# A new order of work on five queues of an RWKV block, and two results moved to the other PSUM bank pair

## The chip, the cores and the metric

The kernel runs on one core of a Trainium2 chip. Its time is the device time of one execution in microseconds (us), and times are compared by their medians. The engines are called PE (TensorE), ACT (ScalarE), DVE (VectorE), POOL (GpSimd) and SP (SyncE, which only issues DMAs).

## The reference

One layer of an RWKV-6 kind on x of 32 sequences x 128 tokens x 512 channels, in float32, with 32 heads of 16 channels:

```python
xn = _ln(x, ln1_w, ln1_b)
sx = _token_shift(xn, state[:, i1])
xxx = jnp.tanh((xn + sx * maa_x) @ maa_w1).reshape(b, l, 5, 1, EXTRA_MAA)
xxx = jnp.matmul(xxx, maa_w2).reshape(b, l, 5, E)
x5 = xn[:, :, None] + sx[:, :, None] * (maa_stack + xxx)
w = jnp.exp(-jnp.exp(time_decay + jnp.tanh(x5[:, :, 1] @ decay_w1) @ decay_w2))
r, k, v = x5[:, :, 3] @ Wr.T, x5[:, :, 0] @ Wk.T, x5[:, :, 2] @ Wv.T     # reshaped to heads
g = jax.nn.silu(x5[:, :, 4] @ Wg.T)
def step(s, rkvw):
    r_t, k_t, v_t, w_t = rkvw
    a = k_t[:, :, :, None] * v_t[:, :, None, :]
    out = jnp.einsum('bhk,bhkd->bhd', r_t, u * a + s)
    return (a + w_t[:, :, :, None] * s, out)
# att: outs of the scan over tokens, normalised by head (gn)
x = x + att * g @ Wo.T
xk, xr = xn2 + sx2 * ffn_maa_k, xn2 + sx2 * ffn_maa_r                    # of a second _ln and shift
x = x + sigmoid(xr @ ffn_Wr.T) * (square(relu(xk @ ffn_Wk.T)) @ ffn_Wv.T)
```

## The kernel before

The 32 sequences are worked in 16 blocks of two (NB = 2). A software pipeline runs over steps -2 to 17; each step works on several blocks at once, each piece of work having a name and a lag in blocks, its entry in AHEAD. In step i the scan of block i is done, with the mixes and the projections k, r, v, g of block i+1, the first layer norm of block i+2, and the group norm, output projection and feed-forward of blocks i-1 and i-2.

Nothing is scheduled when the kernel runs. For each engine a list written out by hand gives the names in the order in which its queue issues them: PE_ORDER, ACT_ORDER, DVE_ORDER, POOL_ORDER and SP_ORDER for the steps in the middle, and PE_EDGE, ACT_EDGE and so on for steps -1, 0 (DVE, POOL and SP only), 15 (LAST) and 16. A name on one engine waits by semaphores for what it needs of the others; each engine works strictly through its list. The middle orders hold for 15 steps on PE and ACT (0 to 14), for 14 on DVE and POOL (1 to 14).

What the names are, with the line of their main instruction:

- The scan, in 8 units a block (4 channel groups x 2 sequences). `A0` to `A7`: 64 small matmuls each, of the levels within a chunk (L1144, L1151) into the one bank `at_ps`. `E0` to `E7`: ACT's copy of it to SBUF (L974). `V0` to `V7`: the read-out, 16 matmuls on the states (L1201, L1205), which do not need `E`, and 32 on the copied levels (L1214), which do. `An` needs `E(n-1)` done, `Vn` needs `En`, and `En` needs `V(n-1)` done.
- `hs_0`, `hs_1` (L1332): sums over heads, into all four banks of `pairs`; DVE takes them out with v (L796 to L802), and POOL adds the lagged terms (`hs` and `bon`, L558 to L568).
- `kt0`, `kt1` (PE L1164, ACT L1032) and `kv0`, `kv1` (PE L1175, DVE L823 and L827): the state that the first half of a sequence hands to the second. `dec0`, `dec1` (ACT L1038) scale the incoming state by the decay; the second operation of `kv` waits for it.
- `chain0`, `chain0b`, `chain0c` (and 1): decay products on DVE (L649 to L731), of sequence 0 or 1 of the block; `rch0`, `rch0b` (and 1) the same for r on POOL. The semaphore `kchain` counts the steps of the chain. `kt1` and `A4` need all of `chain1`, `hs_1` its first part. The masks `M0` to `M7` of SP are DMAs that lay r out for `A0` to `A7`, 8 each, and need `rch`.
- `mixV`, `mixW`, `mixK`, `mixR`, `mixG`: the five mixed inputs. PE makes them singly or in pairs (`mixWV`, `mixKR`, L1266; `mixG`, L1299), DVE takes them out of PSUM (L778), POOL adds xn (L544, L548).
- `k`, `r`, `v`, `g` (L1223, L1234), `z` and `decay` (L1305, L1311), `wo` and `wv` and `rr` (L1242), `kk` (L1223); `.0` and `.1` are halves. `yT`, `xT`, `x2T` are turns by transposes (L1250), `vt` the turn of v (L1338), `h` the first product of the mixes (L1287, L1292).
- `gn_sum` to `gn_scale`, `ln1_stats`, `ln1` (DVE L743), `ln2_stats`, `ln2`: the norms. `att0`, `att1`, `attb0`, `attb1`, `aT0`, `aT1`: the scan's result, added up (DVE L818) and turned (PE L1186, ACT L1050). `xr` is DVE's L871.

PSUM: `pairs` is two pairs of banks, bank 0 and bank 1 in BANK. Each named product takes one of them, `hs` both. `readers_before` walks PE's order and makes each product wait for the reader of the product that last had its pair:

```python
for name_, step_, other in reversed(turns[:n]):
    if other == which:
        ...
            out.append((mix_ready, blk.count(5, turn_no(name_, blk) + 1)))
```

A product's own waits all stand ahead of its first matmul; in `mixKR` and `mixWV` those of both halves do.

Two of the stages that the lists name, on DVE:

```python
elif name in ("kv0", "kv1"):
    ve.wait_ge(kv_done, a.count(2, b + 1))
    ve.tensor_tensor(t, t, headall...)          # L823
    ve.wait_ge(kvm_ready, a.count(2, b + 1))
    ve.wait_ge(decayed, a.count(2, b + 1))
    ve.tensor_tensor(kvs[b][:, :], ...)         # L827
```

Of the kernel before, what the change touches and what calls it, by code (L numbers as in the profile page):

```python
# [53 lines left out]
BANK = {"mixW": 0,  # L54
 "mixV": 1,
 "wv": 1,
 "vt_1": 1,
 "v": 1,
 "mixK": 1,
 "mixR": 0,  # L60
 "z": 1,
# [36 lines left out]
    "kt0": 0, "kt1": 0, "kv0": 0, "kv1": 0, "F0": 1, "F1": 0, "dec0": 0, "dec1": 0, "attb1": -1, "attb0": 0, "aT1": -1, "aT0": 0}  # L98


PE_ORDER = ["kt0", "V7", "hs_0", "kv0", "A0", "mixWV", "aT1", "V0", "wv.0", "wv.1", "A1", "vt_1", "V1", "hs_1", "A2", "V2",
 "v.0", "v.1", "A3", "mixKR", "kt1", "V3", "z", "kv1", "k.0", "yT", "k.1", "decay", "A4", "mixG", "aT0", "r.0",
 "xT", "r.1", "A5", "V4", "wo.0", "wo.1", "g.0", "A6", "V5", "x2T", "g.1", "h", "A7", "V6", "vt_0", "kk.0",
 "kk.1", "rr.0", "rr.1"]
ACT_ORDER = ["kt0", "dec0", "E0", "att1", "E1", "vtm1", "E2", "gn_square", "gn_std", "v", "E3", "kt1", "z", "yT", "dec1",
 "k", "decay", "xT", "E4", "r", "E5", "E6", "x2T", "g", "h", "att0", "E7", "vtm0", "kk", "rr"]
DVE_ORDER = ["attb1", "hs_0", "kv0", "mixV", "mixW", "gn_sum", "chain1", "wv", "chain1b", "hs_1", "gn_var", "chain1c",
 "mixK", "gn_rec", "attb0", "ln1_stats", "mixR", "kv1", "ln1", "mixG", "xT", "wo", "ln2_stats", "ln2", "chain0",
 "x2T", "g", "xr", "chain0b", "chain0c"]
POOL_ORDER = ["hs_0", "bon0", "mixV", "gn_sub", "hs_1", "rch1", "rch1b", "mixW", "wv", "mixK", "gn_scale", "ln1_stats", "yT",  # L110
 "mixR", "mixG", "bon1", "ln2_stats", "rch0", "rch0b"]
SP_ORDER = ["x", "S0", "M1", "F1", "M2", "M3", "out", "x2", "S1", "M4", "M5", "F0", "M6", "M7", "M0"]


LAST = NBLK - 1
# [1 line left out]
        "ln2", "x2T", "kk", "rr", "wv")  # L117
POST = ("gn_sum", "xr", "gn_sub", "gn_square", "gn_var", "gn_std", "gn_rec", "gn_scale", "yT", "wo", "ln2_stats",
        "ln2", "x2T", "kk", "rr", "wv")
PE_EDGE = {-1: ["mixKW", "mixR", "k.0", "k.1", "z", "decay", "r.0", "mixV", "r.1", "mixG", "v.0", "v.1", "g.0", "xT", "g.1",  # L120
      "h", "vt_0"],
    LAST: ["kt0", "V7", "kv0", "hs_0", "aT1", "A0", "wv.0", "vt_1", "wv.1", "A1", "V0", "V1", "hs_1", "A2", "A3", "kt1",
      "V2", "kv1", "yT", "V3", "A4", "aT0", "wo.0", "A5", "V4", "yT@0", "wo.1", "A6", "V5", "wo@0", "x2T", "V6",
      "x2T@0", "A7", "V7+", "kk.0", "aT1+", "kk.1", "kk@0", "rr.0", "yT@1", "rr.1", "rr@0"],
    LAST + 1: ["wo@1", "wv.0", "x2T@1", "wv.1", "kk@1", "wv@0", "rr@1", "wv@1"]}
ACT_EDGE = {-1: ["k", "z", "decay", "r", "v", "xT", "g", "h", "vtm0"],
    LAST: ["kt0", "dec0", "E0", "att1", "vtm1", "gn_square", "E1", "gn_std", "E2", "kt1", "dec1", "E3", "yT", "E4",
      "att0", "gn_square@0", "gn_std@0", "E5", "yT@0", "E6", "x2T", "E7", "x2T@0", "att1+", "gn_square@1", "kk",
      "gn_std@1", "kk@0", "yT@1", "rr@0", "rr"],
    LAST + 1: ["x2T@1", "kk@1", "rr@1"]}  # L130
DVE_EDGE = {-1: ["mixK", "mixW", "mixR", "ln1_stats", "ln1", "mixV", "mixG", "chain0", "chain0b", "chain0c", "xT", "g"],
    0: ["hs_0", "kv0", "chain1", "mixV", "mixW", "hs_1", "chain1b", "chain1c", "mixK", "mixR", "ln1_stats", "attb0",
      "ln1", "kv1", "mixG", "xT", "chain0", "chain0b", "chain0c", "g"],
    LAST: ["attb1", "kv0", "hs_0", "gn_sum", "chain1", "wv", "gn_var", "chain1b", "gn_rec", "chain1c", "hs_1", "kv1",
      "attb0", "gn_sum@0", "gn_var@0", "gn_rec@0", "wo", "ln2_stats", "ln2", "wo@0", "ln2_stats@0", "ln2@0", "x2T",
      "attb1+", "xr", "x2T@0", "gn_sum@1", "gn_var@1", "gn_rec@1"],
    LAST + 1: ["wo@1", "ln2_stats@1", "ln2@1", "x2T@1", "wv", "wv@0", "wv@1"]}
POOL_EDGE = {-1: ["mixK", "mixW", "ln1_stats", "mixR", "mixV", "mixG", "rch0", "rch0b"],
    0: ["hs_0", "bon0", "mixV", "rch1", "rch1b", "hs_1", "mixW", "bon1", "mixK", "ln1_stats", "mixR", "mixG", "rch0",
      "rch0b"],  # L140
    LAST: ["hs_0", "bon0", "rch1", "gn_sub", "rch1b", "wv", "gn_scale", "hs_1", "yT", "gn_sub@0", "gn_scale@0", "yT@0",
      "bon1", "ln2_stats", "ln2_stats@0", "gn_sub@1", "gn_scale@1", "yT@1"],
    LAST + 1: ["ln2_stats@1", "wv"]}
SP_EDGE = {-1: ["F0", "x", "S0+", "M0"],
    0: ["M1", "x", "F1", "M2", "M3", "out", "x2", "S1", "M4", "M5", "F0", "M6", "M7", "M0"],
    LAST: ["S0", "M1", "F1", "x2@0", "x2@1", "M2", "M3", "M4", "out", "x2", "S1", "M5", "M6", "M7"],
    LAST + 1: ["out", "out@0", "out@1"]}
# [28 lines left out]
def build(nc, A):  # L176
    ctx = ExitStack()
    with ctx:
# [158 lines left out]
        for step_ in range(-2, NBLK + 2):  # L337
            table_ = BANK_FIRST if step_ == -1 else BANK_LAST if step_ >= LAST else BANK
            for item_ in PE_EDGE.get(step_, PE_ORDER if step_ < LAST else []):
                if "@" in item_ or "+" in item_ or item_.endswith(".1"):  # L340
# [45 lines left out]
        def _(sp):  # L386
# [35 lines left out]
            def step(i, at_):  # L422
                for name in SP_EDGE.get(i, SP_ORDER if i < LAST else []):
                    if "@" in name:
# [53 lines left out]
        def _(gp):  # L478
# [139 lines left out]
            def step(i, at_):  # L618
                for name in POOL_EDGE.get(i, POOL_ORDER if i < LAST else []):
                    if "@" in name:  # L620
                        tail(name[:-2], int(name[-1]))
                    elif ran(name, i):
                        stage(name, i, at_)
# [4 lines left out]
        def _(ve):  # L628
# [314 lines left out]
        def _(ac):  # L943
# [178 lines left out]
        def _(pe):  # L1122
# [367 lines left out]
```

## Time and profile before

| | |
|---|---|
| three runs | 1506.95, 1514.07, 1514.45 us |
| median | 1514.07 us |
| the profiled execution | 1514.45 us, span 1512.7 us |
| PE, DVE, POOL, ACT busy | 95%, 60%, 40%, 34% of the span |
| one step in the middle | some 90 us |

The span is the time from the first to the last instruction of the profile; the 1.8 us beside it lie around them. Busy is the time in which an engine had an instruction in execution. In the timelines below a row is one or more instructions of the same line in a row: start, length, engine, line, operation, result from operands, shape and count, and in brackets how long the engine had been idle before them and what ended that.

### The profile page before, as it was taken

To read this page: it belongs to the slowest core of one execution; us is meant where nothing else is said; L and a number is where in the kernel's file an instruction comes from. 1 tells how busy PE (TensorE), PEld (TensorE's weight loads), DVE (VectorE), ACT (ScalarE), POOL (GpSimd) and SP (SyncE) were. 2 spreads that over 40 slices of the span, in tenths; PEclk is the share of its full clock that TensorE was granted. 3 is DMA by queue.
4 is the path that set the end of the run, shared out by engine and by line. 5 is a ranking of instruction groups with operands and counts; after the bars stand their busy time and mean duration, and the time that the engine had idled before them with its cause. 6 is when DMAs were issued, how large, how long until landed. Compare 5 with 4: busy or idle time off the path is not lost.

```text
span 1512.7 us, 52040 instructions
## 1 busy us (share of the span) xinstructions
PE 1443.9 (95%) x22980; PEld 1074.9 (71%) x22980; DVE 910.2 (60%) x1990; ACT 517.4 (34%) x910; POOL 599.2 (40%) x528
## 2 busy tenths in 40 slices
PE   8988999999999999999999999999999999999888
PEld 7867776757778676876767778576776757777464
DVE  3667557565676656657574676657657565665542
ACT  1323423424333333423433332333423424332332
POOL 3343515225262432615235262443615226262421
PEclk9999999999999999999999999999999999999899
DMA  8011102011010111102011110111102011010110
GB/s 309 6 42 49 42 12 69 18 40 54 28 55 15 41 54 37 55 12 70 18 41 54 28 55 14 41 55 38 55 19 63 18 40 54 14 55 15 56 33 28
DMA packets 56449, 68.13 MB, mean 45 GB/s; under 512 B 23264, under 2 KB 40032, under 8 KB 55200
## 3 DMA queue, kind: packets, MB, share of 16 engines
q1 hardware_dynamic: 56224, 64.79, 13.9%
q8 instruction: 182, 2.98, 0.8%
q14 instruction: 43, 0.35, 0.1%
HBM read 43.75 MB, written 8.39 MB: 34 GB/s over the span
## 4 chain that ended last, share of the span: by engine, by line
PE 84%; DVE 8%; SPq 3%; issue 2%; ACT 1%; DMA 1%; POOL 1%; DVEq 0%; ACTq 0%; POOLq 0%
PE pairs L1223 32%; PE pairs L1242 20%; PE at_ps L1151 4%; PE pairs L1234 4%; PE at_ps L1144 3%; SPq L406 3%; DVE x L778 3%; PE pairs L1250 3%; PE pairs L1266 3%; PE att_ps L1214 2%; PE pairs L1287 2%; PE pairs L1332 1%; PE pairs L1305 1%; PE pairs L1311 1%; PE pairs L1299 1%
## 5 line engine op out<-in xcount | busy, mean ns | idle before, releaser
L1223 PE MATMUL pairs<-x,wts 128*128 128x256 f32 x1760 | 397.0, 380 | 1.0 <-DVE lag L802 0.5
L1223 PEld LDWEIGHTS pairs<-x,wts 128*128 128x128 f32 x1760 | 328.4, 190 | 51.1 <-issue 7.0
L974 ACT ACTIVATE at<-at_ps 128x512 f32<-128x512 f32 x128 | 76.4, 597 | 386.1 <-PE at_ps L1151 193.5
L548 POOL TENSOR_TENSOR x<-x,xnT 128x1024 f32<-128x1024 f32 (+1 forms) x79 | 158.4, 2005 | 65.3 <-DVE x L778 65.3
L778 DVE SCALAR_TENSOR_TENSOR x<-pairs,vecs,sx 128x256 f32<-128x256 f32 x316 | 129.0, 474 | 87.0 <-PE pairs L1266 76.9
L558 POOL TENSOR_TENSOR bonv<-bonv,lag 128x256 f32<-128x256 f32 x32 | 27.1, 848 | 226.7 <-DVE lag L798 226.7
L1151 PE MATMUL at_ps<-rm,kc 128*16 128x128 f32 (+1 forms) x2048 | 112.8, 278 | 3.3 <-issue 3.3
L1223 PE MATMUL pairs<-yT,wts 128*128 128x256 f32 x512 | 113.8, 380 | 1.3 <-DVE gT L809 1.3
L1242 PE MATMUL pairs<-wts,cen 128*128 128x512 f32 x240 | 108.9, 606 | 4.5 <-DVE x L778 4.5
L1242 PE MATMUL pairs<-wts,yT 128*128 128x512 f32 x240 | 107.1, 599 | 1.6 <-POOL yT L585 1.6
L1223 PEld LDWEIGHTS pairs<-yT,wts 128*128 128x128 f32 x512 | 95.9, 190 | 14.2 <-DVE gT L809 1.5
L1242 PE MATMUL pairs<-wts,sx 128*128 128x512 f32 x240 | 105.6, 592 | 0.0
L1144 PEld LDWEIGHTS at_ps<-rm,kc 128*8 128x8 f32 (+5 forms) x6144 | 67.6, 97 | 53.0 <-issue 34.8
L818 DVE TENSOR_TENSOR bonv<-att_ps,bonv 128x512 f32<-128x512 f32 x32 | 21.2, 663 | 126.9 <-PE att_ps L1214 126.9
L490 POOL TENSOR_TENSOR rstd<-mv,consts 128x2 f32<-128x2 f32 x31 | 6.0, 195 | 230.9 <-DVE mv L739 230.9
L1144 PE MATMUL at_ps<-rm,kc 128*8 128x32 f32 (+5 forms) x6144 | 84.4, 196 | 11.9 <-DMA rm<-rst 10.0
L846 DVE TENSOR_TENSOR x<-pairs,x 128x1024 f32<-128x1024 f32 x15 | 18.4, 1225 | 115.3 <-PE pairs L1242 115.3
L1242 PEld LDWEIGHTS pairs<-wts,cen 128*128 128x128 f32 x240 | 44.9, 192 | 57.6 <-issue 51.1
L1242 PEld LDWEIGHTS pairs<-wts,yT 128*128 128x128 f32 x240 | 44.3, 190 | 52.8 <-issue 51.5
L1151 PEld LDWEIGHTS at_ps<-rm,kc 128*16 128x16 f32 (+1 forms) x2048 | 77.9, 104 | 4.8 <-issue 4.4
L1242 PEld LDWEIGHTS pairs<-wts,sx 128*128 128x128 f32 x240 | 45.4, 190 | 50.5 <-issue 49.7
L1214 PE MATMUL att_ps<-at,vtm 64*32 64x64 f32 x4096 | 59.7, 224 | 9.6 <-ACT at L974 8.3
(197 smaller groups left out, 2626.1 us busy)
## 6 DMA issues: line engine op xcount, KB each, us to landing
rm<-rst SPq DMA_DIRECT2D x1024, 12.0 KB
xu<-in_x SPq DMA_DIRECT2D x16, 512.0 KB, 3.9
wts<-in_wts SPq DMA_DIRECT2D x8, 1024.0 KB, 14.5
kvs<-in_s SPq DMA_DIRECT2D x32, 256.0 KB, 2.9
s<-in_s SPq DMA_DIRECT2D x32, 256.0 KB, 3.9
x<-in_x SPq DMA_DIRECT2D x15, 512.0 KB, 5.1
out<-sx SPq DMA_DIRECT2D x15, 512.0 KB, 3.0
prev<-in_prev SPq DMA_DIRECT2D x32, 4.0 KB, 3.8
```

The lines of the kernel that those rows point to most:

```text
L406: sp.dma_start(rm[p][S * h:S * (h + 1), h, :], rst[S * h:S * (h + 1), b, g, R16C:R64A])\
L548: gp.tensor_tensor(t, t, old, ALU.add).then_inc(x5_ready, 1)
L778: last = ve.scalar_tensor_tensor(seqs(mixed(name, a), g), ps[:, :, g * L:(g + 1) * L], vecs[:, vec, g:g + 1], seqs(sx, g), ALU.add, ALU.mult)
L974: ac.activation(at[:, :, :], at_ps[:, :].rearrange("p (h t) -> p h t", h=HG), ACT.Copy)\
L1144: pe.matmul(out[32 * quad:32 * quad + m, :, col:col + 4], kc4[b][:, g, hi - m:hi], rm[p][:, :, cr:cr + 4], start=True, stop=True)
L1151: last = pe.matmul(out[64 * c + lo:64 * c + lo + m, :, 16 * s:16 * s + 16], kc16[b][:, g, first:first + m], rm[p][:, :, cr:cr + 16], start ...
L1214: last = pe.matmul(o[to:to + 32, c, quad, :], vtm[b][rows_, first:first + 32], at[rows_, h, :], start=False, stop=(g == G - 1), skip_group ...
L1223: last = pe.matmul(ps[:, g // 2, TB * (g % 2):TB * (g % 2 + 1)], wts[:, m, k, g * P:(g + 1) * P], source[:, k, :], start=(k == 0), stop=(k ...
L1234: last = pe.matmul(ps[:, 0, TB * g:TB * (g + 1)], wts[:, WK, k, g * P:(g + 1) * P], source[:, k, :], start=(k == 0 and g == 0), stop=(k == ...
L1242: last = pe.matmul(ps[:, b, :], source[:, k, b * L:(b + 1) * L], wts[:, m, k, :], start=(k == 0), stop=(k == G - 1))
L1250: last = pe.transpose(ps[:, g // 2, n:n + L], source(g, b), ident[:, :])
L1266: last = pe.matmul(bank(name, i)[:, b, g * L:(g + 1) * L], maa2[b][lo:lo + MAA, g * P:(g + 1) * P], h1[lo:lo + MAA, b * L:(b + 1) * L], st ...
```

## The change

It changes tables only. No instruction is added or taken out, apart from the order and the waits that follow from it. `vt_1` and `v` move from bank 1 to bank 0. The orders of PE, ACT, DVE and POOL are written anew; SP's order in the middle stays, and its order in step -1 changes. The main moves:

- PE: `V7` ahead of `kt0`, `A0` ahead of `kv0`, `V3` ahead of `kt1`, `V4` ahead of `A5`; `V5` and `A6` ahead of `g.0`, with `V5` first.
- ACT: `gn_square` ahead of `E2`, `dec1` ahead of `yT`, `E4` ahead of `xT`.
- DVE: `ln1_stats` ahead of `hs_1`, `chain1b` and `gn_rec` behind it, `kv1` ahead of `mixR`, `mixG` ahead of `ln1`, `chain0` ahead of `xT`, `chain0b` ahead of `xr`.
- POOL: `mixW` ahead of `rch1`, `wv` ahead of `rch1b`, `bon1` ahead of `mixK`, `ln1_stats` and `mixR` ahead of `yT`, `rch0` ahead of `ln2_stats`.
- The edges: in step -1 `z` between the halves of `k`; in step 0 DVE's mixes ahead of `chain1`; in step 15 `V0` ahead of `wv.1`, `kt1` and `V2` ahead of `A3` on PE, and on DVE `kv0` first and `gn_var`, `wv`, `hs_1` ahead of `chain1b`.

```diff
- "vt_1": 1,
- "v": 1,
+ "vt_1": 0,
+ "v": 0,
...
-PE_ORDER = ["kt0", "V7", "hs_0", "kv0", "A0", "mixWV", "aT1", "V0", "wv.0", "wv.1", "A1", "vt_1", "V1", "hs_1", "A2", "V2",
- "v.0", "v.1", "A3", "mixKR", "kt1", "V3", "z", "kv1", "k.0", "yT", "k.1", "decay", "A4", "mixG", "aT0", "r.0",
- "xT", "r.1", "A5", "V4", "wo.0", "wo.1", "g.0", "A6", "V5", "x2T", "g.1", "h", "A7", "V6", "vt_0", "kk.0",
+PE_ORDER = ["V7", "kt0", "hs_0", "A0", "kv0", "mixWV", "aT1", "V0", "wv.0", "wv.1", "A1", "vt_1", "V1", "hs_1", "A2", "V2",
+ "v.0", "v.1", "A3", "mixKR", "V3", "kt1", "z", "kv1", "k.0", "yT", "k.1", "decay", "A4", "mixG", "aT0", "r.0",
+ "xT", "r.1", "V4", "A5", "wo.0", "wo.1", "V5", "A6", "g.0", "x2T", "g.1", "h", "A7", "V6", "vt_0", "kk.0",
  "kk.1", "rr.0", "rr.1"]
-ACT_ORDER = ["kt0", "dec0", "E0", "att1", "E1", "vtm1", "E2", "gn_square", "gn_std", "v", "E3", "kt1", "z", "yT", "dec1",
- "k", "decay", "xT", "E4", "r", "E5", "E6", "x2T", "g", "h", "att0", "E7", "vtm0", "kk", "rr"]
-DVE_ORDER = ["attb1", "hs_0", "kv0", "mixV", "mixW", "gn_sum", "chain1", "wv", "chain1b", "hs_1", "gn_var", "chain1c",
- "mixK", "gn_rec", "attb0", "ln1_stats", "mixR", "kv1", "ln1", "mixG", "xT", "wo", "ln2_stats", "ln2", "chain0",
- "x2T", "g", "xr", "chain0b", "chain0c"]
-POOL_ORDER = ["hs_0", "bon0", "mixV", "gn_sub", "hs_1", "rch1", "rch1b", "mixW", "wv", "mixK", "gn_scale", "ln1_stats", "yT",
- "mixR", "mixG", "bon1", "ln2_stats", "rch0", "rch0b"]
+ACT_ORDER = ["kt0", "dec0", "E0", "att1", "E1", "vtm1", "gn_square", "E2", "gn_std", "v", "E3", "kt1", "z", "dec1", "yT",
+ "k", "decay", "E4", "xT", "r", "E5", "E6", "x2T", "g", "h", "att0", "E7", "vtm0", "kk", "rr"]
+DVE_ORDER = ["attb1", "hs_0", "kv0", "mixV", "mixW", "gn_sum", "chain1", "wv", "ln1_stats", "hs_1", "gn_var", "chain1b",
+ "gn_rec", "chain1c", "mixK", "kv1", "mixR", "attb0", "mixG", "ln1", "chain0", "xT", "wo", "ln2_stats", "ln2",
+ "x2T", "g", "chain0b", "xr", "chain0c"]
+POOL_ORDER = ["hs_0", "bon0", "mixV", "gn_sub", "hs_1", "mixW", "rch1", "wv", "rch1b", "bon1", "mixK", "gn_scale",
+ "ln1_stats", "mixR", "yT", "mixG", "rch0", "ln2_stats", "rch0b"]
...
     LAST: ["kt0", "V7", "kv0", "hs_0", "aT1", "A0", "wv.0", "vt_1", "wv.1", "A1", "V0", "V1", "hs_1", "A2", "A3", "kt1",
-      "V2", "kv1", "yT", "V3", ...
+    LAST: ["kt0", "V7", "kv0", "hs_0", "aT1", "A0", "wv.0", "vt_1", "V0", "wv.1", "A1", "V1", "hs_1", "A2", "kt1", "V2",
+      "A3", "kv1", "yT", "V3", ...
...
-    LAST: ["attb1", "kv0", "hs_0", "gn_sum", "chain1", "wv", "gn_var", "chain1b", "gn_rec", "chain1c", "hs_1", "kv1",
+    LAST: ["kv0", "attb1", "hs_0", "gn_sum", "chain1", "gn_var", "wv", "hs_1", "chain1b", "gn_rec", "chain1c", "kv1",
```

## Rows read from the trace of the kernel before

**Rows 1.** The page: its span, and the busy time of each engine.

```profile
span 1512.7 us, 52040 instructions
...
PE 1443.9 (95%) x22980; PEld 1074.9 (71%) x22980; DVE 910.2 (60%) x1990; ACT 517.4 (34%) x910; POOL 599.2 (40%) x528
```

**Rows 2.** Stretch of one step: length, PE busy (count), granted clock, DMA share, GB/s.

```profile
772.30:862.20 89.90, 88.11 (x1426) 1.00 0.14 41
```

**Rows 3.** Two of PE's 16 rows of waits, steps 1 to 14: us, times, longest.

```profile
PE pairs L1305 <- DVE x L778: 6.1, 14, 0.4
...
PE pairs L1266 <- issue: 3.8, 4, 2.0
```

**Rows 4.** Timeline of PE in the step from 772.3 us.

```profile
776.35 1.17 PE L1266 MATMUL pairs<-h,maa 32*128 32x128 f32 x32 [0.30 <-DVE lag L802]
...
778.23 0.32 PE L1201 MATMUL att_ps<-rst,s 128*32 128x64 f32 x8
...
778.59 0.46 PE L1214 MATMUL att_ps<-at,vtm 64*32 64x64 f32 x32
779.32 7.13 PE L1242 MATMUL pairs<-wts,cen 128*128 128x512 f32 x16 [0.27 <-DVE x L778]
...
787.77 0.66 PE L1338 MATMUL pairs<-ident,vT 128*128 128x128 f32 x4 [0.15 <-DVE sx L878]
...
799.61 0.57 PE L1144 MATMUL at_ps<-rm,kc 128*4 128x32 f32 x46
...
800.80 1.17 PE L1266 MATMUL pairs<-h,maa 32*128 32x128 f32 x32
...
808.76 1.04 PE L1250 MATMUL pairs<-ident,cen 128*128 128x128 f32 x8
...
815.44 1.16 PE L1299 MATMUL pairs<-hg,maag 32*128 32x128 f32 x16
...
820.48 1.04 PE L1250 MATMUL pairs<-ident,xu 128*128 128x128 f32 x8
...
824.90 0.57 PE L1144 MATMUL at_ps<-rm,kc 128*4 128x32 f32 x46
...
826.29 0.46 PE L1214 MATMUL att_ps<-at,vtm 64*32 64x64 f32 x32
826.68 7.13 PE L1242 MATMUL pairs<-wts,yT 128*128 128x512 f32 x16
```

**Rows 5.** Timeline of ACT in the same step.

```profile
802.59 0.59 ACT L1032 ACTIVATE maag<-kv_ps 64x512 f32<-64x512 f32 x1 [1.11 <-PE kv_ps L1164]
803.20 1.28 ACT L993 ACT_TABLE_LOAD   x1
804.88 0.28 ACT L993 ACTIVATE zt<-pairs 128x128 f32<-128x128 f32 x1 [0.39 <-PE pairs L1305]
...
811.65 1.27 ACT L1038 ACTIVATE kvs<-kvs,du 128x128 f32<-128x128 f32 x4
```

**Rows 6.** Timeline of DVE in the same step.

```profile
802.02 1.66 DVE L778 SCALAR_TENSOR_TENSOR x<-pairs,vecs,sx 128x256 f32<-128x256 f32 x4 [3.58 <-PE pairs L1266]
...
806.08 1.63 DVE L778 SCALAR_TENSOR_TENSOR x<-pairs,vecs,sx 128x256 f32<-128x256 f32 x4
...
813.03 0.69 DVE L827 TENSOR_TENSOR kvs<-kv_ps,kvs 128x512 f32<-128x512 f32 x1 [4.72 <-ACT kvs L1038]
813.64 3.18 DVE L743 TENSOR_SCALAR xu<-xu,mv,rstd 128x512 f32<-128x512 f32 x2
```

**Rows 7.** Timeline of POOL in the same step: the add of mixG.

```profile
818.47 2.17 POOL L548 TENSOR_TENSOR x<-x,xnT 128x1024 f32<-128x1024 f32 x1 [1.93 <-DVE x L778]
```

**Rows 8.** L743 in the whole execution: ns least/median/most.

```profile
L743 DVE TENSOR_SCALAR xu<-xu,mv,rstd x32: 535/866/2404, 10.1 to 1269.2; 128x512 f32<-128x512 f32 x32
```

**Rows 9.** Timeline of PE in the last block.

```profile
1429.20 0.82 PE L1144 MATMUL at_ps<-rm,kc 128*4 128x32 f32 x48 [3.70 <-DMA rm<-rst]
```

**Rows 10.** Timeline of DVE in the last block: the last operation of chain1.

```profile
1428.60 0.61 DVE L731 COPY k<-kT 128x64 f32<-128x64 f32 x1
```

More of the change, by code:

```diff
@@ L119 @@
         "ln2", "x2T", "kk", "rr", "wv")
-PE_EDGE = {-1: ["mixKW", "mixR", "k.0", "k.1", "z", "decay", "r.0", "mixV", "r.1", "mixG", "v.0", "v.1", "g.0", "xT", "g.1",
+PE_EDGE = {-1: ["mixKW", "mixR", "k.0", "z", "k.1", "decay", "r.0", "mixV", "r.1", "mixG", "v.0", "v.1", "g.0", "xT", "g.1",
       "h", "vt_0"],
-    LAST: ["kt0", "V7", "kv0", "hs_0", "aT1", "A0", "wv.0", "vt_1", "wv.1", "A1", "V0", "V1", "hs_1", "A2", "A3", "kt1",
-      "V2", "kv1", "yT", "V3", "A4", "aT0", "wo.0", "A5", "V4", "yT@0", "wo.1", "A6", "V5", "wo@0", "x2T", "V6",
-      "x2T@0", "A7", "V7+", "kk.0", "aT1+", "kk.1", "kk@0", "rr.0", "yT@1", "rr.1", "rr@0"],
+    LAST: ["kt0", "V7", "kv0", "hs_0", "aT1", "A0", "wv.0", "vt_1", "V0", "wv.1", "A1", "V1", "hs_1", "A2", "kt1", "V2",
+      "A3", "kv1", "yT", "V3", "A4", "aT0", "wo.0", "V4", "A5", "yT@0", "wo.1", "A6", "V5", "wo@0", "x2T", "V6",
+      "A7", "x2T@0", "V7+", "kk.0", "aT1+", "kk.1", "kk@0", "rr.0", "yT@1", "rr.1", "rr@0"],
@@ L125 @@
     LAST + 1: ["wo@1", "wv.0", "x2T@1", "wv.1", "kk@1", "wv@0", "rr@1", "wv@1"]}
[L126 to L129, printed above, removed]
+ACT_EDGE = {-1: ["z", "k", "decay", "r", "v", "xT", "g", "h", "vtm0"],
+    LAST: ["kt0", "dec0", "E0", "att1", "vtm1", "gn_square", "E1", "gn_std", "E2", "kt1", "E3", "yT", "dec1", "E4",
+      "att0", "gn_square@0", "gn_std@0", "E5", "yT@0", "E6", "x2T", "x2T@0", "E7", "att1+", "gn_square@1", "kk",
+      "gn_std@1", "yT@1", "kk@0", "rr@0", "rr"],
@@ L130 @@
     LAST + 1: ["x2T@1", "kk@1", "rr@1"]}
 DVE_EDGE = {-1: ["mixK", "mixW", "mixR", "ln1_stats", "ln1", "mixV", "mixG", "chain0", "chain0b", "chain0c", "xT", "g"],
-    0: ["hs_0", "kv0", "chain1", "mixV", "mixW", "hs_1", "chain1b", "chain1c", "mixK", "mixR", "ln1_stats", "attb0",
-      "ln1", "kv1", "mixG", "xT", "chain0", "chain0b", "chain0c", "g"],
-    LAST: ["attb1", "kv0", "hs_0", "gn_sum", "chain1", "wv", "gn_var", "chain1b", "gn_rec", "chain1c", "hs_1", "kv1",
+    0: ["hs_0", "kv0", "mixV", "mixW", "chain1", "hs_1", "chain1b", "chain1c", "mixK", "mixR", "kv1", "attb0",
+      "ln1_stats", "ln1", "mixG", "xT", "chain0", "chain0b", "chain0c", "g"],
@@ L137 @@
     LAST + 1: ["wo@1", "ln2_stats@1", "ln2@1", "x2T@1", "wv", "wv@0", "wv@1"]}
-POOL_EDGE = {-1: ["mixK", "mixW", "ln1_stats", "mixR", "mixV", "mixG", "rch0", "rch0b"],
-    0: ["hs_0", "bon0", "mixV", "rch1", "rch1b", "hs_1", "mixW", "bon1", "mixK", "ln1_stats", "mixR", "mixG", "rch0",
+POOL_EDGE = {-1: ["mixK", "mixW", "mixR", "ln1_stats", "mixV", "mixG", "rch0", "rch0b"],
+    0: ["hs_0", "bon0", "mixV", "mixW", "rch1", "hs_1", "bon1", "rch1b", "mixK", "mixR", "ln1_stats", "mixG", "rch0",
       "rch0b"],
-    LAST: ["hs_0", "bon0", "rch1", "gn_sub", "rch1b", "wv", "gn_scale", "hs_1", "yT", "gn_sub@0", "gn_scale@0", "yT@0",
-      "bon1", "ln2_stats", "ln2_stats@0", "gn_sub@1", "gn_scale@1", "yT@1"],
+    LAST: ["hs_0", "bon0", "gn_sub", "rch1", "hs_1", "bon1", "rch1b", "gn_scale", "wv", "yT", "gn_sub@0", "gn_scale@0",
+      "yT@0", "ln2_stats", "ln2_stats@0", "gn_sub@1", "gn_scale@1", "yT@1"],
     LAST + 1: ["ln2_stats@1", "wv"]}
-SP_EDGE = {-1: ["F0", "x", "S0+", "M0"],
+SP_EDGE = {-1: ["x", "F0", "M0", "S0+"],
     0: ["M1", "x", "F1", "M2", "M3", "out", "x2", "S1", "M4", "M5", "F0", "M6", "M7", "M0"],
```

## The prediction, made before the changed kernel was run

> **What bounds the kernel now.** I read the page first, for the share of each engine. The reader is to see that TensorE (PE) is busy 1443.9 us of 1512.7 us and no other engine over 60% [rows 1]. Then the stretch table: one whole step, two sequences' worth of work, takes 89.9 us from one `kt0` to the next, with PE busy 88.11 us at the full granted clock, 1.00 [rows 2]. So the 14 steps 1 to 14 are one dense PE queue, and an order of work can win only the holes in it. The list of PE's waits over these steps prices the holes: the largest is `z`, 6.1 us in all for DVE's mix evictions [rows 3]. All rows of that list that name a producer add up to some 26 us, 1.7% of the time: the most that any order could win there.
>
> Last I read PE's queue in order of time through one step, to see which name starts when, and beside it ACT, DVE and POOL at the places where the new order moves something. I go by the step from 772.3 to 862.2. The question at each place is: does PE now arrive before the data?
>
> **Head of the step** (`V7` ahead of `kt0`, `A0` ahead of `kv0`). `V7` is done 0.53 us sooner, DVE takes `attb1` sooner and is free when `hs_0` lands. From there DVE sets the pace: eviction of `hs_0`, the two operations of `kv0`, `mixV`; PE shows that as waits of 0.30 us before `mixWV` and 0.27 us before `wv` [rows 4]. The head gains about 0.12 us; bounds 0 and 0.57, the two waits whole.
>
> **`vt_1` and `v` to bank 0.** `vt_1` was in the bank of `wv` and waited 0.15 us for its eviction [rows 4]. In bank 0 it follows `mixW`, evicted long before: 0.15 us gained. `hs_1` needs both banks, so it still waits for `wv`'s eviction, which is over by then. `v` follows `hs_1` in either bank. `mixKR` waits for `v`'s eviction, as before, since its waits stand in front of both halves. Nothing else changes.
>
> **`V4` ahead of `A5`, `V5` ahead of `A6`.** This one is about PE alone. `A3`, followed by something else than a read-out, takes 799.61 to 800.80 = 1.19 us. A read-out takes 0.36 us to its last kind of matmul (778.23 to 778.59) and 0.39 us from there (826.29 to 826.68), 0.75 us. Apart they would be 1.94 us. But `A5` directly followed by `V4` takes 824.90 to 826.68 = 1.78 us, because the read-out's first matmuls run inside the tail of `A5`; `A6` with `V5` reads the same [rows 4]. In the new order the read-out comes first, and its last matmuls are followed by the levels. Twice 0.16 us is lost: +0.32 us a step. Bounds: 0, if the levels start inside the read-out's tail as well, and 0.5 us. The Trainium skill (TensorEngine Tiling (Array Packing), Key Properties) says that changing the tiling mode, not the tile, drains the engine. By it the pair costs one more change in the new order; it puts a sign on the term and no number, and the trace's 1.78 against 1.94 us agrees with the sign.
>
> **`kv1` ahead of `mixR` on DVE, `dec1` ahead of `yT` on ACT, `V3` ahead of `kt1` on PE.** PE's `yT` goes to bank 0, so it needs `mixR` evicted. Before, DVE evicted `mixR` from 806.08 for 1.63 us, to 807.71, and PE came to `yT` at 808.76 [rows 4, 6]: 1.05 us of slack. Now `kv1` is in front of it, and its second operation needs `dec1` from ACT. Before, it stood 4.72 us waiting for that, from 808.3 to 813.03, with nothing urgent behind it [rows 6]. ACT's new chain is: `kt1` on PE ends 0.8 us later, at about 803.25, as `V3` is ahead of it. The copy of 0.59 us ends at about 803.95, then the table load of 1.28 us to 805.25, `z` 0.28 us, and `dec1` 1.27 us [rows 5], to 806.85. Then kvs 0.69 us on DVE and `mixR` 1.63 us with 0.1 us between each: 809.3. PE wants `yT` at 808.76. A wait of 0.55 to 0.6 us appears where there was none, and as everything after it is dense it is never given back: +0.6 us. Bounds 0 (if the table load hides elsewhere) and 1.3 us (a longer `chain1c` ahead of all of this).
>
> **`mixG` ahead of `ln1` on DVE.** This is the second place. Before, `ln1` ran from 813.64 to 816.8, ahead of `mixG`, and PE took `xT` at 820.48 [rows 4, 6]. Now DVE is to evict `mixG` first, and PE makes that only at 815.44 plus 1.16 us. DVE is done with it at 818.3 (1.63 us as for `mixR`); `ln1` follows. Undisturbed it takes twice 0.54 us, to 819.4, and is hidden. But POOL's add of `mixG`, 2.17 us, starts at the same moment (818.47) [rows 7], and `ln1` beside POOL took 3.18 us for the two [rows 6]; one such operation takes 535 ns at the least, 866 in the median and 2404 at the longest [rows 8]. With 3.18 us it ends at 821.5, 1.0 us late. I take 0.3 us, as the first of the two can start before POOL does; bounds 0 and 1.0. The Trainium skill (SBUF — State Buffer, on the shared port pair) says that whichever of such a DVE operation and a GpSimd one starts first holds the pair for its whole instruction. By it the second half of `ln1` waits for the end of the add, 820.6, and ends near 821.1, 0.6 us late. The spread of 535 to 2404 ns agrees with it.
>
> **`chain1b` behind `hs_1`, `ln1_stats` ahead of it, `bon1` and `rch` forward, `chain0` ahead of `xT`, `chain0b` ahead of `xr`.** DVE loses its slack ahead of `mixK`: it stood idle for 3.58 us before it [rows 6] and now has `chain1b` more to do, some 3 us by an estimate from the small operations of these rows, less the 1 us or so by which `hs_1` is evicted sooner. `z` already waits 0.4 us for `mixK` [rows 3], so anything late there goes straight to PE. I take 0, bound +1.0 us. The earlier eviction of `hs_1` meets `v` just in time either way. `chain0` has 10 us and more until its readers. The `xr` that comes later is still 3 us ahead of `rr`. SP's order in the loop is the same.
>
> **A step** is then -0.12 - 0.15 + 0.32 + 0.6 + 0.3 = +0.95 us, times 14 = +13.3 us.
>
> **Last block (step 15).** There `kt1` is moved ahead of `V2` and `A3`. It covers the 3.70 us that `A3` waited for its DMA [rows 9], if the chain it needs is done. But on DVE `wv` and the eviction of `hs_1` now go ahead of `chain1b`, which had been over, with `chain1c`, at 1429.2 (1428.60 and 0.61 us) [rows 10]; `hs_1` on PE needs `wv` evicted, which needs `gn_var` done, which needs a square on ACT. I estimate 5 us for these, so the chain ends at some 1434, and `kt1`, with `V2` and `A3` behind it, starts 3 us later than it did; later holes may take up some of it. +3 us, bounds -2 and +6. At the start `k.1` behind `z` covers under 1 us; I leave it out.
>
> **Sum.** The profiled execution took 1514.45 us (span 1512.7), which is 0.4 us over the median. 1514.45 + 13.3 + 3 = 1530.75; against the median 1530.4. I predict 1530.5 us, +1.1%. What a measurement of this kernel can tell from no change is about 0.5%, 7.5 us, since its three times lie 7.5 us apart.
>
> **Rivals.**
> - *The two new waits don't come* (ACT's table load and POOL's add miss them). A step is then -0.27 + 0.32 = +0.05 us, the whole 1514.45 + 0.7 + 3 = 1518: the same. For it: both terms are under 1 us, at the end of chains of four or five operations. Against it: the `yT` chain has no part that varies, each of its terms is a row. Chance 0.25.
> - *DVE comes late to `mixK`.* With 1 us a step before `z` added to the forecast, 1530.75 + 14 = 1545. For it: small DVE operations that take 0.16 us on an idle POOL take 0.8 us beside it, and POOL now has no pause there. Chance 0.15.
> - *Faster: PE's holes for "issue" close.* In steps 1 to 14 PE stood some 13 us for no producer, as the 3.8 us before the mixes show [rows 3], in holes of up to 2 us. They follow runs of hundreds of small matmuls; the new order breaks `A5 V4` and `A6 V5` differently and adds `kt0` and `kv0` elsewhere. If all of them went and the new waits stayed away, 1518 - 13 = 1505. It decides from about 11 of the 13 us. Against it: the count of small matmuls is the same, and nearly all runs of them stay whole. Chance 0.13.
> - The forecast, 0.47, with 1522 to 1538 as its own range.
>
> Slower by over 0.5%: 0.47 + 0.15 = 0.62; within: 0.25; faster: 0.13. The range, 1509 to 1546, takes in the second rival's end and most of the first.
>
> **What would show it.** A wait of PE before `yT` (L1250 on `cen`) for DVE's L778, 0.5 us, in every step; one before `xT` (L1250 on `xu`) for DVE's L743; none before L1338 for L878; `V4` to `wo` 1.94 us instead of 1.78; steps of 90.9 instead of 89.9 us; in the last block `kt1` (L1164) waiting for DVE's L731. The prediction is wrong if `yT` shows no wait, which would mean `dec1` was done sooner than I think, or if `z` waits over 0.8 us.

## The result and the profile after

The changed kernel takes 1586.05 us (median of 4 runs, 1582.46 to 1586.55), against 1512.77 us for the kernel before, measured beside it: a ratio of 1.0487, 95% interval 1.0454 to 1.0520. It is 4.9% slower. I had forecast slower, but 1.1%, and the measured time lies far above the range. Its profiled execution took 1589.06 us with a span of 1587.3 us, 74.6 us over the span of before [rows 1].

The stretches, cut at PE's `V7` or `kt0` as each order begins, say where: steps 2 to 13 take 1143.4 us (231.1 to 1374.5) instead of 1090.0 (227.0 to 1317.0), 53.4 us more; step 14 takes 94.5 instead of 88.5; from the last `kt0` to the end it is 118.3 instead of 107.2; what lies ahead of step 2 adds 4 us. Three of the steps of the changed kernel, as its stretch table has them (columns as in [rows 2]):

```profile
425.50:518.90 93.40, 88.93 (x1441) 1.00 0.13 39
805.20:900.00 94.80, 90.19 (x1432) 0.98 0.13 38
326.50:425.50 99.00, 92.70 (x1435) 0.95 0.12 37
```

The reader is to see two things. Even the shortest step is 93.4 us, 3.5 us over the step of [rows 2]. And nine of the twelve have a lower granted clock, 0.95 to 0.98, with PE busy longer for the same matmuls. The waits of PE of the changed kernel, in steps 1 to 13 (columns as in [rows 3]), name the holes:

```profile
PE kv_ps L1164 <- DVE k L731: 21.0, 12, 2.2
PE pairs L1305 <- DVE x L778: 11.2, 13, 0.9
PE pairs L1250 <- DVE xu L743: 7.5, 13, 0.6
```

The first is new and is the largest: `kt1` waits for the end of `chain1c`, 1.75 us in the mean. The second is `z`, at 0.9 us instead of 0.4 [rows 3]. The third is `xT` waiting for `ln1`, as forecast. `yT` has no row. One step of PE in order of time, at the place that answers to 801.9 to 808.8 of before:

```profile
834.15 0.46 PE L1214 MATMUL att_ps<-at,vtm 64*32 64x64 f32 x32
836.58 0.66 PE L1164 MATMUL kv_ps<-ident,k 128*128 128x128 f32 x4 [1.97 <-DVE k L731]
838.14 1.23 PE L1305 MATMUL pairs<-x,dec 128*64 128x128 f32 x16 [0.91 <-DVE x L778]
839.30 0.65 PE L1175 MATMUL kv_ps<-vtm,maag 64*32 64x32 f32 x32
839.89 4.93 PE L1234 MATMUL pairs<-x,wts 128*128 128x256 f32 x16
...
857.12 1.06 PE L1250 MATMUL pairs<-ident,xu 128*128 128x128 f32 x8 [0.58 <-DVE xu L743]
```

Two holes, 1.97 and 0.91 us, and then `kv1` and `k.0` are slow: `kv1` takes 0.65 us, 0.46 in the kernel before, and 16 matmuls of `k.0` take 4.93 us, 3.72 before. The granted clock fell from its upper level, 2.4 GHz, to the lower, 1.2 GHz, at about 839 us, and was back at 843, during `k.0`, as the stretch table around it shows:

```profile
836.00:839.00 3.00, 1.51 (x20) 0.99 0.26 86
839.00:843.00 4.00, 4.00 (x47) 0.58 0.09 24
843.00:846.00 3.00, 3.00 (x20) 1.00 0.06 17
```

Now DVE ahead of it, the timeline of `chain1b` (L683 to L703) in the changed kernel, and POOL's at the same time:

```profile
824.71 0.62 DVE L683 TENSOR_TENSOR t<-t 128x128 f32<-128x128 f32 x1
825.26 2.39 DVE L685 TENSOR_TENSOR kT<-kT,t 128x256 f32<-128x256 f32 x1
827.68 0.78 DVE L688 COPY kc<-kT 128x384 f32<-128x384 f32 x1
828.38 0.84 DVE L691 TENSOR_TENSOR cu<-t 128x32 f32<-128x32 f32 x1
829.14 2.39 DVE L692 TENSOR_TENSOR cu<-t 128x32 f32<-128x32 f32 x1
...
832.93 0.55 DVE L703 TENSOR_TENSOR kT<-kc,t 128x384 f32<-128x384 f32 x1
```

```profile
825.14 2.22 POOL L548 TENSOR_TENSOR x<-x,xnT 128x1024 f32<-128x1024 f32 x1
827.33 0.92 POOL L500 TENSOR_TENSOR rT<-rT,t 128x256 f32<-128x256 f32 x1
828.32 0.83 POOL L506 TENSOR_TENSOR rst<-rT,consts 128x384 f32<-128x384 f32 x1
829.11 2.35 POOL L591 TENSOR_TENSOR sx<-sx,x 128x1024 f32<-128x1024 f32 x1
```

The same operations in the kernel before, beside a POOL that stood idle from 788.5:

```profile
788.60 0.42 DVE L685 TENSOR_TENSOR kT<-kT,t 128x256 f32<-128x256 f32 x1
...
789.46 0.21 DVE L692 TENSOR_TENSOR cu<-t 128x32 f32<-128x32 f32 x1
...
790.37 0.55 DVE L703 TENSOR_TENSOR kT<-kc,t 128x384 f32<-128x384 f32 x1
```

An operation of 0.21 us takes 2.39, and ends at 831.53, 0.07 us after POOL's add of `wv`; the other one of 2.39 us ends at 827.65, 0.29 us after POOL's add of `mixW`. `chain1b` takes 8.8 us instead of 3.3 (787.63 to 790.92 before). Some 4.2 of the 5.5 us are these two operations; most of the rest is small ones beside POOL's shorter operations, as L691, 0.84 us instead of 0.21. `chain1c` follows, ends at 836.5, and `kt1` starts at once. The Trainium skill (SBUF — State Buffer, Who interferes with whom) says that a two-input tensor operation of DVE with both inputs in SBUF contends with a GpSimd instruction that reads SBUF, and that the one that comes second is fully blocked, not slowed in part. The trace agrees, 2.39 us against 0.21. I had drawn on the same rule for `ln1` and not for `chain1b`.

### The profile page after: what moved, and what is told of

The parts are those of the page before. It is cut to its first block, busy times and chain, and to the rows that moved or that the text cites. A ratio compares the mean times of both kernels' runs of the same rounds, so it can differ in the third digit from the quotient of the medians.

```text
span 1587.3 us, 52041 instructions
## 1 busy us (share of the span) xinstructions
PE 1477.1 (93%) x22980; PEld 1088.7 (69%) x22980; DVE 960.4 (61%) x1990; ACT 518.7 (33%) x910; POOL 609.2 (38%) x528
## 4 chain that ended last, share of the span: by engine, by line
PE 72%; DVE 23%; issue 2%; ACT 1%; SPq 1%; POOL 1%; DMA 0%; DVEq 0%; ACTq 0%; POOLq 0%
PE pairs L1223 21%; PE pairs L1242 20%; PE pairs L1234 4%; DVE x L778 4%; PE at_ps L1151 3%; PE pairs L1250 3%; PE at_ps L1144 3%; DVE xu L743 2%; DVE kT L685 2%; PE att_ps L1214 2%; DVE cu L692 2%; PE pairs L1332 2%; PE pairs L1287 2%; PE pairs L1305 1%; PE pairs L1266 1%
## 5 line engine op out<-in xcount | busy, mean ns | idle before, releaser
L500 POOL TENSOR_TENSOR rT<-rT,t 128x256 f32<-128x256 f32 x32 | 38.0, 1189 | 146.2 <-DVE lag L665 146.2
L649 DVE SCALAR_TENSOR_TENSOR lag<-rT,vecs,kT 128x128 f32<-128x128 f32 x128 | 42.5, 394 | 83.5 <-ACT rT L965 83.5
L517 POOL TENSOR_TENSOR rT<-rT,cu 128x384 f32<-128x384 f32 x32 | 31.8, 994 | 154.3 <-DVE cu L696 154.3
```

Source lines behind the costliest of these rows:

```text
L500: gp.tensor_tensor(leaf[:, :, 2:4], leaf[:, :, 2:4], t2[:, :].rearrange("p (f q) -> p f q", q=2)[:, :, 0:1] .broadcast_to([P, G * 32, 2]), ...
L517: gp.tensor_tensor(sub[:, :, 1:4, :], sub[:, :, 1:4, :], cu[:, :, 0:3].unsqueeze(3).broadcast_to([P, G * 8, 3, 4]), ALU.mult)\
L649: last = ve.scalar_tensor_tensor(lag[:, g, 0:L], rb[:, g, :], vecs[:, FAAAA, g:g + 1], kb[:, g, :], ALU.mult, ALU.mult)
```

## The experiments

Each kernel ran beside the kernel before on the same chip; a ratio is that of the medians to the kernel before, with its 95% interval. Theory A: the move of `chain1b` behind `hs_1` costs what it does because POOL's long adds of `mixW` and `wv` were moved to just then. Its rivals: the place in DVE's order alone, or the other edits together.

**Two ways to part the chain from POOL's adds.** The first moves the chain back:

```diff
-DVE_ORDER = [... "wv", "ln1_stats", "hs_1", "gn_var", "chain1b", "gn_rec", ...
+DVE_ORDER = [... "wv", "chain1b", "hs_1", "gn_var", "ln1_stats", "gn_rec", ...
```

> The changed kernel with one swap on DVE: chain1b again ahead of hs_1, ln1_stats behind gn_var. POOL's order stays. Theory A (chain1b is slow in the changed kernel because it now runs beside POOL's add of mixW and of wv, each over 2 us): chain1b takes some 3.3 us instead of 8.7, the waits of PE before kt1 (30.6 us in all) go, z's falls from 0.9 to 0.4, and the steps in which the granted clock fell to 0.98 are gone. The wait before yT that I had forecast should now appear, 0.5 us a step. Total some 1535 to 1545. Theory B (most of the loss is elsewhere: the lost overlap of A5 V4, A6 V5 and the clock): not under 1570.

Measured: 1549.33 us, 1.0250 (1.0224 to 1.0277). In its trace `chain1b` takes 3.3 us again, `kt1` waits in the last block alone, and `z` waits 0.4 us. The second leaves DVE alone and moves POOL's two adds:

```diff
-POOL_ORDER = ["hs_0", "bon0", "mixV", "gn_sub", "hs_1", "mixW", "rch1", "wv", "rch1b", ...
+POOL_ORDER = ["hs_0", "bon0", "mixV", "mixW", "gn_sub", "wv", "hs_1", "rch1", "rch1b", ...
```

> The changed kernel with DVE's order untouched; only POOL's mixW and wv go ahead of hs_1, so that POOL has short operations alone while chain1b runs. Theory A: the same gain as with chain1b moved back, or more: 1530 to 1545, and single operations of L685 and L692 fall from 2.4 us to under 0.9. Rival (chain1b is late because of its place in DVE's order, whatever POOL does): within 10 us of the changed kernel, 1577 or over, with the wait before kt1 still above 1 us.

Measured: 1547.23 us, 1.0235 (1.0215 to 1.0255), 38 us under the changed kernel with not one DVE instruction moved. The timeline of DVE in this kernel:

```profile
807.15 0.96 DVE L685 TENSOR_TENSOR kT<-kT,t 128x256 f32<-128x256 f32 x1
...
809.05 0.21 DVE L692 TENSOR_TENSOR cu<-t 128x32 f32<-128x32 f32 x1
...
810.66 0.55 DVE L703 TENSOR_TENSOR kT<-kc,t 128x384 f32<-128x384 f32 x1
```

`chain1b` now takes 4.6 us in the same place; POOL's shorter operations are still beside it. `kt1` waits only in the last block. The wait at `yT` that I expected, in the first of these two kernels, came out in neither. In its place stands another, of which this is the row in the list of PE's waits (the kernel with POOL's adds moved):

```profile
PE pairs L1234 <- ACT zt L993: 5.1, 14, 0.4
```

**The same pair of moves, put into the kernel before.** First DVE's alone, then POOL's with it:

```diff
-DVE_ORDER = [... "wv", "chain1b", "hs_1", "gn_var", "chain1c", "mixK", ...
+DVE_ORDER = [... "wv", "hs_1", "gn_var", "chain1b", "chain1c", "mixK", ...
```

> The kernel before with chain1b moved behind hs_1 and gn_var on DVE, nothing else. POOL's order is that of before, so rch1b, which waits for the chain, holds mixW and wv back until the chain is nearly over. Theory A (the chain is slow only beside POOL's long adds): chain1b stays under 4.5 us, no single L685 or L692 over 1.0 us; kt1 waits under 0.5 us a step; but POOL's mixW and wv are late and push mixK's add, so k.0 and yT may wait: 1515 to 1540. Rival (the place in DVE's order alone makes chain1b late): kt1 waits over 1.5 us a step, +40 us or more.

Measured: 1529.58 us, 1.0129 (1.0112 to 1.0147). `chain1b` takes 3.2 to 3.8 us in the steps looked at, L685 is 1067 ns at most, and `kt1` does not wait. What costs is `k.0`, held for POOL's half add of `mixK`, 16.2 us in 13 times. The row in this kernel's list of PE's waits, steps 1 to 14:

```profile
PE pairs L1234 <- POOL x L544: 16.2, 13, 1.6
```

```diff
-POOL_ORDER = [... "hs_1", "rch1", "rch1b", "mixW", "wv", "mixK", ...
+POOL_ORDER = [... "hs_1", "mixW", "rch1", "wv", "rch1b", "mixK", ...
```

> As the kernel with chain1b moved behind hs_1 alone, and POOL's mixW ahead of rch1 and wv ahead of rch1b too. Theory A: L685 and L692 go to 2.4 us, chain1b takes over 8 us, kt1, which stands ahead of V3 here, waits 2.5 us or more a step: +50 to +75 us on before, 1560 to 1585. Rival: as the kernel with DVE's move alone, within 10 us.

Measured: 1560.5 us, 1.0340 (1.0324 to 1.0356). The time, at the lower end, and `kt1`'s waits, 35.2 us in 13 times, are as theory A has them. `chain1b` takes 7.8 us, a little less than the 8 expected, and it is not L685 and L692 that are held this time but L683 and L691: which operation meets the add is a matter of tenths of a us. The row in the list of PE's waits, then the timelines of DVE and of POOL in this kernel:

```profile
PE kv_ps L1164 <- DVE k L731: 35.2, 13, 3.1
```

```profile
812.36 1.66 DVE L683 TENSOR_TENSOR t<-t 128x128 f32<-128x128 f32 x1
...
815.72 2.37 DVE L691 TENSOR_TENSOR cu<-t 128x32 f32<-128x32 f32 x1
```

```profile
811.69 2.18 POOL L548 TENSOR_TENSOR x<-x,xnT 128x1024 f32<-128x1024 f32 x1
...
815.55 2.46 POOL L591 TENSOR_TENSOR sx<-sx,x 128x1024 f32<-128x1024 f32 x1
```

L683 ends at 814.02, 0.15 us after the first add, and L691 at 818.09, 0.08 us after the second.

So the place in DVE's order costs 1.3% here and POOL's order beside it 2.1% more. The chain's place is not free either way: where POOL waits for the chain, POOL's adds come late.

**The granted clock.** The hole before `kt1` was filled with idle matmuls, which write what `kt1` overwrites; its wait for the chain was put behind them:

```diff
+                if b == 1 and 0 < at_.off < LAST:
+                    for _ in range(13):
+                        pe.matmul(kv_ps[:, 0:P], ident[:, :], ident[:, :], start=True, stop=True)
                 pe.wait_ge(kchain, at_.count(2 * NK, NK * (b + 1)))
```

> The changed kernel with 13 idle matmuls of 128x128 on the identity in front of kt1's wait, steps 1 to 14, about 1.6 us of work in a hole of 1.4 to 2.1 us; kt1's result is not affected. Theory C (part of the loss is the granted clock, which falls after the hole): the steps at 0.95 to 0.98 go back to 1.00 and the kernel gains 15 to 30 us on the changed one, 1556 to 1571, though it has more work. Rival (the clock falls for another reason, or the fall costs nothing): no gain, or a loss of up to 5 us.

Measured: 1583.49 us, 1.0490 (1.0473 to 1.0506): no gain in time. But the clock is whole, as this kernel's stretch table has it:

```profile
265.20:1309.90 1044.70, 1009.24 (x15965) 1.00 0.13 38
834.50:929.50 95.00, 91.77 (x1461) 1.00 0.14 42
```

The first row is eleven steps from `kt1` to `kt1`, the second one step. Eleven steps of the changed kernel, from its own stretch table:

```profile
231.08:1278.88 1047.80, 992.87 (x15674) 0.98 0.13 38
```

The 13 matmuls took 3.2 us, more than the hole, and what the clock gave they took back. With 8:

> As the kernel with 13 idle matmuls ahead of kt1, but with 8. The 13 took 3.2 us, more than the hole of 2 us, and every step came out at 95.0 us at a granted clock of 1.00. 8 should take 1.95 us and fit the hole. Theory C (the fall of the clock costs 1 to 5 us in most steps of the changed kernel): all steps at 1.00 and 93.6 to 94.2 us long, total 1565 to 1573, 10 to 20 us under the changed kernel. Rival (the fall costs nothing, since PE is behind the chain anyway): 1583 or over.

Measured: 1572.15 us, 1.0398 (1.0373 to 1.0424), some 13 us under the changed kernel by the ratios, 7 to 20 by their intervals, with more work in it. The rival is out: the clock's fall costs time. Of its twelve steps from 266 us on, eleven are at 1.00; the one at 0.97 has a hole of 2.2 us without a producer ahead of `kv0`. Such a hole doesn't always bring the fall: one of 2.3 us ahead of `kv0` at 996.9 us lies in a step at 1.00. Three of them, from its stretch table:

```profile
645.80:740.50 94.70, 91.05 (x1449) 1.00 0.14 39
...
1023.20:1116.60 93.40, 90.53 (x1451) 1.00 0.14 39
...
453.10:552.50 99.40, 93.71 (x1457) 0.97 0.12 35
```

**`ln1` and the last block**, each in the changed kernel:

```diff
-DVE_ORDER = [... "attb0", "mixG", "ln1", "chain0", ...
+DVE_ORDER = [... "attb0", "ln1", "mixG", "chain0", ...
```

> The changed kernel with ln1 again ahead of mixG on DVE. Theory: the wait of 0.58 us before xT (L743) goes in 13 steps, 7.5 us: about 1578 to 1580. Rival: ln1 beside POOL's other adds makes mixG late and the wait comes back there: no change.

Measured: 1583.39 us (1571.55 to 1587.62), 1.0462 (1.0416 to 1.0508). In the trace, which is of the fastest of its four executions, PE's wait for L743 is gone, and in the stretch table a step at clock 1.00 takes 92.7 us:

```profile
793.40:886.10 92.70, 88.66 (x1440) 1.00 0.14 39
```

The time by itself doesn't settle it, as its interval reaches that of the changed kernel. The lists of step 15 as before (four `LAST` entries of the diff, taken back):

> The changed kernel with the four lists of step 15 as they were before. Theory: the stretch from the last kt0 to the end, 118.3 us against 107.2 before, falls back by 9 to 11 us: about 1576. Rival (the last block is longer because it inherits a late state from step 14): falls by under 4 us.

Measured: 1579.17 us, 1.0447 (1.0420 to 1.0474), 6 us less by the ratios, under what I expected, and not clear of the noise, as the intervals overlap. The stretch from the last `kt0` to the end, in the profiled executions, settles it: 108.6 us (1469.1 to 1577.7), 9.7 less than in the changed kernel, where the rival allowed 4. In the changed kernel's last block, by the timeline of PE:

```profile
1501.58 1.12 PE L1164 MATMUL kv_ps<-ident,k 128*128 128x128 f32 x4 [7.48 <-DVE k L731]
```

and with the old lists:

```profile
1494.37 1.11 PE L1164 MATMUL kv_ps<-ident,k 128*128 128x128 f32 x4 [0.61 <-DVE k L731]
```

**Three repairs at once**: POOL's adds moved, `ln1` first, the last block's lists of before.

> The changed kernel with three repairs: POOL's mixW and wv ahead of hs_1, ln1 ahead of mixG on DVE, and the lists of step 15 as before. If the parts add up, it is the run with POOL repaired alone (1547) less 7.5 us for xT and 10 us for the last block: 1527 to 1533, 1.2% over before, of which 5 us are the lost overlap of V4 A5 and V5 A6 and 5 us z's late table load. Rival (a further cost hides behind the chain): over 1540.

Measured: 1526.25 us, 1.0103 (1.0080 to 1.0125), just under the range that I expected. That range took 7.5 and 10 us for the two smaller repairs; by the ratios of their own runs, 4 and 6 us with wide intervals, it would have been some 1537. Its profiled execution is 12.0 us longer than that of before: 2.7 us in steps 2 to 13 (1092.7 us), 4.9 ahead of step 2, 4.4 behind step 13. The small parts below, each put into the kernel before alone, come to 0.36, 0.31 and 0.19%, much of the 1.0% that is left. I made no run with the new lists of steps -1 and 0 alone, so what they cost ahead of step 2 stays open.

**The small parts.** `V4` ahead of `A5` and `V5` ahead of `A6`:

```diff
- "xT", "r.1", "A5", "V4", "wo.0", "wo.1", "g.0", "A6", "V5", ...
+ "xT", "r.1", "V4", "A5", "wo.0", "wo.1", "g.0", "V5", "A6", ...
```

> The kernel before with nothing changed but PE's order V4 ahead of A5 and V5 ahead of A6. Theory: the read-out's first matmuls no longer run inside the tail of the levels, 0.16 us each: +0.32 us a step, 15 steps, +4.8 us, 1516 against 1511 of before. Rival: the levels start inside the read-out's tail as well: no change.

Measured: 1515.33 us, 1.0036 (1.0022 to 1.0050), 5.4 us by the ratio.

```diff
-PE  ... "kt1", "V3", "z"           +PE  ... "V3", "kt1", "z"
-ACT ... "z", "yT", "dec1"          +ACT ... "z", "dec1", "yT"
-DVE ... "mixR", "kv1", "ln1"       +DVE ... "kv1", "mixR", "ln1"
```

> The kernel before with three moves: V3 ahead of kt1 on PE, dec1 ahead of yT on ACT, kv1 ahead of mixR on DVE. What I had forecast: PE waits 0.55 us before yT for mixR, +8 us. What the runs with the chain repaired show instead: 0.37 us before k.0 for ACT's z, whose table load now starts later, in bank 1 which k.0 takes over, and no wait at yT; that would give +5 us and L1234 waiting for L993 14 times.

Measured: 1515.66 us, 1.0031 (1.0017 to 1.0045). There is no wait at `yT`; in one step `mixR`'s eviction ends at 812.69 us and `yT` starts at 812.78. PE's wait for `z`:

```profile
PE pairs L1234 <- ACT zt L993: 5.0, 14, 0.4
```

```diff
- "vt_1": 1,                          + "vt_1": 0,
- "v": 1,                             + "v": 0,
-PE_ORDER = ["kt0", "V7", "hs_0", "kv0", "A0", ...
+PE_ORDER = ["V7", "kt0", "hs_0", "A0", "kv0", ...
```

> The kernel before with what I hold to be the gaining parts alone: vt_1 and v in bank 0, and on PE V7 ahead of kt0 and A0 ahead of kv0. Theory: 0.15 us before vt_1 and 0.12 us at the head of each step are gained, 3.8 us in all: 1507 against 1511. Rival (each of these waits only moves to the next name): no change.

Measured: 1517.96 us, 1.0047 (1.0028 to 1.0066): slower, where both parts should gain. Taken apart:

> The kernel before with vt_1 and v in bank 0 and nothing else. Bank and head together were 0.47% slower, though their profiled steps 2 to 13 were 0.26 us shorter each. If the bank alone is the good part: the wait before L1338 for L878, 0.15 us, is gone and the time is 2 us under before, 1510 against 1512. If it is the bank that costs: 1516 or over.

Measured: 1509.89 us, 0.9992 (0.9978 to 1.0006).

> The kernel before with V7 ahead of kt0 and A0 ahead of kv0 on PE and nothing else. If it is the head that costs, by holes without a producer (issue, up to 2 us) that now fall ahead of kv0: 1516 or over. If not: 1510 to 1512.

Measured: 1515.24 us, 1.0019 (1.0007 to 1.0032). The head costs, 0.2%, a little less than the 1516 us that I had set as the mark. Its list of PE's waits has a row that the kernel before has not:

```profile
PE kv_ps L1175 <- issue: 4.6, 3, 2.1
```

`kv0` now follows `V7`, `kt0`, `hs_0` and `A0`, all of them small matmuls in a row, and three times PE stood there for up to 2.1 us with nothing to wait for. In the kernel before such holes fell elsewhere. All holes without a producer come to 19.3 us here and to 15.1 in the kernel before, but PE's waits that have a producer are 5.2 us shorter here. So the rows do not show that these holes are the cause, and what makes the head cost stays open. Nor do the parts add up: -0.08% and 0.19% make 0.11%, and together they cost 0.47% (0.28 to 0.66). In the profile of the two together, its fastest execution, steps 2 to 13 are 3.2 us shorter than before and what lies ahead of them 2.9 us longer.

## Why the prediction was wrong, point by point

**The bound.** Right as far as it went: one dense PE queue, in which an order can win little. It priced the holes that could close, some 26 us, and set no such bound on those that could open. The time rose by 73 us.

**`chain1b` behind `hs_1`.** This is the step that failed. I took 0, with +1.0 us as the bound, and the rival built on it was 1545 us. It is 1.75 us of hole at `kt1` in the mean of 12 steps (up to 2.2), 0.5 us more at `z`, and the clock after them. I had the length of the chain (3.3 us) from a place where POOL was idle, and used it at a place where the same diff put two adds of over 2 us; I even wrote that small operations take 0.16 us beside an idle POOL and 0.8 us beside a busy one, and gave it 15%. The blocked operation does not take a fixed price, it takes the rest of POOL's instruction: 2.39 us where that is an add of `mixW` or `wv`. I also looked at `mixK` alone as the reader that would suffer. `kt1` comes first in PE's queue and needs the whole chain. The repair on POOL's side gave 38 us back, more than half of the loss, although it brought the new wait of 5.1 us at `k.0` with it.

**The granted clock.** It was not in the prediction at all. A mean of 0.98 over 1047.8 us is 4% of them, 42 us, at the lower of the two levels, and half of those is lost: 21 us in eleven steps, an estimate from the stretch row (16 to 26, as 0.98 is a rounded figure). The run with 8 idle matmuls, which closes most of the hole before `kt1`, shows some 13 us of it. Over steps 2 to 13 the terms cover the loss: 21 us at `kt1`, by the clocks of the single steps some 22 for the clock, 5 at `z`, 7 at `xT` and 4 for `V4` and `V5` are 59 us, where 53.4 were measured.

**The last block.** Direction and place right (`kt1` waits for L731), size wrong: +11 us in the stretch instead of +3, for `kt1` was 7.5 us late. Moving it ahead of `V2` and `A3` put all three behind the chain. With the lists restored the stretch was 9.7 us shorter.

**`V4 A5`, `V5 A6`.** Right: +0.32 us a step forecast, 4.8 us over 15 steps; 5.4 us measured (3.3 to 7.6).

**`mixG` ahead of `ln1`.** Right in kind: 0.58 us in each of 13 steps, 0.3 taken, 1.0 as the bound. The rule that I set beside it, DVE held until the end of POOL's add, said 0.6.

**`kv1` ahead of `mixR`.** Right that it costs, wrong in place, and too high: I took 0.6 us at `yT`, 8.4 us in all; measured are 0.37 us at `k.0`, 4.7 us in all. The late table load does delay ACT, but the first to want something of ACT there is `k.0`, whose banks `z` held. That wait shifts PE, and `mixR` is done 0.09 us ahead of `yT`, also because `dec1` ends 0.2 us sooner after `kt1` than I had added up. I had followed the bank of `yT` and not that of `k`. Both signs that I had named for being wrong came: no wait at `yT`, and over 0.8 us at `z`.

**Bank and head.** The bank was given 0.15 us a step, 2.1 us in all. The wait is gone from the trace; in the time, 1.2 us with an interval around no change, the gain is neither shown nor ruled out. The head was given a gain of 0.12 us a step and costs 0.2%, for a reason that the runs leave open.

**Rivals.** None of the three was what happened. The second had the right mechanism, DVE beside POOL, but at `mixK` and not at `kt1`, and with 14 us where the repair gave back 38. No version tried beats the kernel before beyond the interval; the bank move alone, 0.9992, comes nearest.

## What to carry to other kernels

When an order moves work on one engine, take each duration from a place where the neighbours are as they will be, not from where the work stood: in these traces a short operation of DVE that meets a long one of POOL takes the rest of the long one. Then follow every reader of what gets late, in the order in which the queues reach them, and every bank that it holds. And in a kernel that keeps PE full, count a hole of 2 us as more than 2 us, since the clock may fall behind it.

## What the runs showed of the hardware

Ahead of the fall of the granted clock looked at above stood a hole of 1.97 us and one of 0.91 us after it. Of steps 2 to 13 of the changed kernel, the three that stayed at 1.00 had 1.05, 1.40 and 1.61 us ahead of `kt1`; those with 1.64 to 2.16 us there had 0.95 to 0.98. That is no rule: the step with 1.38 us was at 0.98, and there a hole of 1.88 us without a producer stood ahead of the fall, while the kernel before has one of 2.04 us, at 957.9, that no fall follows. And matmuls of no use can bring time back: 8 of them in each of 14 steps took 2.05 us of a hole of about that length and made the changed kernel some 13 us faster, while 13 of them, 3.2 us, gained nothing.
